# Key and query stacks built by TensorE selection matmuls, and state products of three heads in one matmul

## The chip, the cores and the metric

The kernel runs on the 8 cores of one Trainium2 chip. Each core computes one batch element of eight, with no exchange between cores. The metric is the device time of the slowest core, in microseconds (us). The kernel before was run three times: 195.6, 195.61 and 198.28 us, median 195.61.

## The reference

For each of 8 batch elements the reference makes 320 token rows of 512 numbers and runs one transformer layer on them.

```
K  = 2 * real(einsum("chn,hnl->chl", C * (exp(dtA) - 1) / A, exp(dtA * l)))   # 192 heads, 64 states, l = 0..511
h  = concat([K, txt])                        # (320, 512): 192 state rows, 128 text rows
x  = layernorm(h)
q, k, v = x @ Wq.T, x @ Wk.T, x @ Wv.T       # 32 query heads, 8 key heads, 16 wide
h  = h + softmax(q k^T / 4) v @ Wo.T + bo
x  = layernorm(h)
gate, up = silu(qlinear(x, w_gate)), qlinear(x, w_up)
h  = h + qlinear(gate * up, w_down)          # 512 -> 2048 -> 512
```

`qlinear` rounds its weights to -1, 0, 1 by their mean absolute value and its activations to 8 bits by the maximum of a row. So each weight matrix needs a sum of absolute values over all of it before it can be rounded.

## The kernel before

Nothing is planned by a library. Each of the five engine programs is written out in order, and semaphores tie them together: an engine runs its own list strictly in order and stops at each wait.

**State rows.** The sums over states are a matrix product by head: 32 coarse steps times 16 fine steps of time. VectorE makes the left factors SF in 8 chunks of 24 heads (`state_factor`, L284, two instructions a chunk: a cosine and a sine part), GpSimd makes the right factors T (L987), and for the chunks in `SUMMED` = 3 to 7 it also adds the two parts (L993), so that TensorE needs one term instead of two. TensorE multiplies them at L397: for each group of three heads and each term three float32 matmuls with 32 weight columns and 16 moving columns, each in its own 32-column strip of the array, into banks 4 and 5 (`KP`). The trace has two records for a float32 matmul, so 264 matmuls are 528 records. ScalarE copies the two halves to SBUF (`copy_kernel`, L773), TensorE turns them by 16 transposes (L406), ScalarE and VectorE copy the rows to `H0` (L796 to L798, L1213 to L1215), VectorE normalises them (L1227, L1228), TensorE transposes those (L431, L435).

**Projections.** `project(n)` (L413) makes keys (n = 0) and four pairs of key groups of queries (n = 1 to 4), four chunks of K each. The text columns are multiplied early (`TEXT`), the state columns at the end (`STATE`). Between them stands `keep_clock` (L376), float32 identity matmuls whose result nobody reads.

**Split and stack.** Scores need float32 accuracy from bfloat16 matmuls, so each projection is split into three bfloat16 parts: part 1 on ScalarE (L812), rest on VectorE (L1234), part 2 on ScalarE (L816), part 3 on VectorE (L1238), into `qp`. A stack of six blocks of 16 rows (96 rows, `KEY_BLOCKS`, `QUERY_BLOCKS`) then lets one bfloat16 matmul with 96 contracted rows sum six products of parts. In the kernel before, all stacks are made by DMA: SBUF to SBUF, six transfers of 80 KB for the keys and six for each of the four query stacks (L330 on SyncE's queue, four of the first query stack on GpSimd's, L1006).

**Attention.** One loop on TensorE over r = 0 to 54. In step r it makes two blocks of score rows (`rows(r)`, L467) whose maxima VectorE takes (L1248); ten steps later (`LAG`, n = r - 10) it makes the transposed scores of unit n (L496, L500), shifted by those maxima, and ScalarE takes the exponentials (L864, two a unit). From n = 6 on, TensorE multiplies values and exponentials (L518, L521). In r = 1 to 9 `keep_clock` matmuls stand in the loop, or, for r = 7 to 9 (`VALUES_AT`), the projection of the values (L445). The maxima are turned by TensorE (L483), split by VectorE (L1255, L1257) and put into the query stack by DMA (`shifts`, L337). After the loop follow the output projection (L548) and the feed-forward stage (L632, L653).

**Weights.** Absolute values are summed by ScalarE: gate and up in 8 instructions (L748), down in 16 (L758, places in `ABS_AT`). Rounding: gate three pieces on GpSimd (L998) and one on ScalarE (L768), up three on GpSimd (L1011) and one on ScalarE, down four on GpSimd (L1022). The down weights are loaded into the gate's raw slots as these come free (L320), on SyncE's queue, ahead of the stacks.

## Time and profile before

| What | Value |
|---|---|
| median of three runs | 195.61 us |
| the profiled execution's own time | 194.62 us |
| its span on the slowest core (core 3) | 192.7 us |
| spans of the eight cores | 188.3 to 192.7 us |
| TensorE matmul, VectorE, ScalarE, GpSimd busy | 135.9, 128.5, 122.5, 60.4 us |
| DMA traffic | 20.00 MB, mean 104 GB/s |

The span runs from the first to the last instruction; some 1.9 us of the execution lie around it. No engine is busy for more than 71% of the span, so stages have to be read one by one.

### The profile page before, as it was taken

How to read it: one execution, taken by the hardware profiler on the slowest of the kernel's cores; microseconds unless marked ns; L12 is line 12 of the kernel's file. 1: busy time of each engine (PE TensorE's matmuls, PEld its weight loads, DVE VectorE, ACT ScalarE, POOL GpSimd, SP SyncE). 2: the span in 40 equal slices, each digit the busy share in tenths (PEclk: the TensorE clock that was granted, in tenths of full speed). 3: DMA queues.
4: the chain of work that ended last, by engine and by line, in shares of the span. 5: the costliest groups of instructions: out<-in, count | busy, mean ns of one | idle time of the engine just before them, and what ended most of it. 6: DMA issues, size and time to landing. Idle time of an engine off the chain costs nothing.

```text
span 192.7 us, 3530 instructions; the slowest of 8 cores (188.3 to 192.7 us)
## 1 busy us (share of the span) xinstructions
PE 135.9 (71%) x1366; PEld 80.5 (42%) x1366; DVE 128.5 (67%) x267; ACT 122.5 (64%) x237; POOL 60.4 (31%) x72
## 2 busy tenths in 40 slices
PE   0004004646899930698899899899999999899970
PEld 0003003546899920487333433434434344345440
DVE  2999999967361430576886877965683848887740
ACT  4999999995534570594876757666554047678500
POOL 2002299995961400297069000000000322211000
PEclk9999999965559997579999999999999999999997
DMA  6899999940199999701200100000000000000030
GB/s 155 250 330 332 322 358 349 321 145 3 43 299 291 265 101 175 112 2 41 67 1 0 32 3 2 1 4 1 0 3 0 0 0 0 0 3 0 0 112 28
DMA packets 7794, 20.00 MB, mean 104 GB/s; under 512 B 1186, under 2 KB 4834, under 8 KB 5986
## 3 DMA queue, kind: packets, MB, share of 16 engines
q1 hardware_dynamic: 7586, 19.45, 36.0%
q0 software_dynamic: 192, 0.33, 1.6%
q8 instruction: 11, 0.18, 0.4%
q14 instruction: 5, 0.04, 0.1%
HBM read 16.49 MB, written 0.66 MB: 89 GB/s over the span
## 4 chain that ended last, share of the span: by engine, by line
PE 57%; ACT 15%; issue 7%; DMA 7%; DVE 6%; POOL 4%; POOLq 0%; DVEq 0%; ACTq 0%
PE banks L496 6%; PE banks L467 6%; PE banks L548 6%; PE banks L518 6%; PE banks L397 5%; DMA work<-work 5%; PE banks L413 4%; PE banks L521 3%; PE banks L632 3%; PE banks L653 3%; ACT work L719 3%; PE banks L376 2%; PE banks L500 2%; PE banks L636 2%; POOL work L981 2%
## 5 line engine op out<-in xcount | busy, mean ns | idle before, releaser
L1248 DVE TENSOR_REDUCE maxima<-banks 128x2 f32<-128x640 f32 x40 | 32.5, 817 | 8.8 <-PE banks L467 8.5
L467 PE MATMUL banks<-work 96*128 96x320 bf16 x80 | 19.0, 320 | 9.9 <-DMA work<-work 9.5
L864 ACT ACTIVATE raw_weights<-banks 128x320 f32<-128x320 f32 x40 | 16.0, 438 | 10.4 <-PE banks L496 7.1
L864 ACT ACTIVATE work<-banks 128x320 f32<-128x320 f32 x40 | 16.5, 438 | 7.1 <-PE banks L496 4.2
L376 PE MATMUL banks<-constants 128*128 128x128 f32 x44 | 9.0, 350 | 15.6 <-DVE moments L1113 15.6
L496 PE MATMUL banks<-work 98*128 98x320 bf16 x64 | 18.4, 304 | 2.0 <-DMA work<-attention_weights 0.8
L1027 POOL TENSOR_SCALAR row_scalars<-row_scalars 128x1 f32<-128x1 f32 x3 | 0.7, 230 | 50.3 <-DVE row_scalars L1319 50.3
L397 PE MATMUL banks<-work 128*32 128x16 f32 x528 | 10.6, 214 | 8.2 <-issue 6.5
L284 DVE TENSOR_TENSOR work<-work,banks 128x768 f32<-128x768 f32 x16 | 14.1, 942 | 2.2 <-PE banks L397 2.2
L748 ACT ACTIVATE quantised_weights<-raw_weights 128x2048 bf16<-128x2048 f32 x8 | 15.2, 1908 | 0.0
L376 PEld LDWEIGHTS banks<-constants 128*128 128x128 f32 x44 | 8.3, 262 | 16.2 <-issue 15.6
L632 PE MATMUL banks<-quantised_weights,raw_weights 128*128 128x512 bf16 x64 | 14.6, 379 | 0.6 <-DVE work L1366 0.5
L397 PEld LDWEIGHTS banks<-work 128*32 128x32 f32 x528 | 10.1, 156 | 8.9 <-issue 6.9
L413 PE MATMUL banks<-quantised_weights,attention_weights 128*128 128x128 f32 (+1 forms) x80 | 13.2, 334 | 0.0
L496 PEld LDWEIGHTS banks<-work 98*128 98x128 bf16 x64 | 5.9, 96 | 17.1 <-ACT work L864 6.8
L413 PEld LDWEIGHTS banks<-quantised_weights,attention_weights 128*128 128x128 f32 x80 | 12.9, 224 | 0.1
L467 PEld LDWEIGHTS banks<-work 96*128 96x128 bf16 x80 | 7.4, 102 | 12.7 <-DMA work<-work 9.7
L1234 DVE SCALAR_TENSOR_TENSOR work<-banks,work 128x320 f32<-128x320 f32 x5 | 2.5, 490 | 14.8 <-ACT work L812 14.8
L548 PE MATMUL banks<-attention_weights,raw_weights 128*128 128x512 f32 x24 | 12.0, 609 | 0.0
L874 ACT ACTIVATE raw_weights<-banks,row_scalars 128x512 f32<-128x512 f32 x10 | 6.8, 682 | 5.5 <-PE banks L632 4.6
L1022 POOL TENSOR_SCALAR quantised_weights<-raw_weights,inverse_weight_scales 128x2048 int16<-128x2048 f32 x4 | 7.8, 1971 | 7.6 <-DVE inverse_weight_scales L1169 7.6
L1011 POOL TENSOR_SCALAR quantised_weights<-raw_weights,inverse_weight_scales 128x2048 int16<-128x2048 f32 x3 | 5.9, 1974 | 13.4 <-DVE work L1238 13.4
(228 smaller groups left out, 310.6 us busy)
## 6 DMA issues: line engine op xcount, KB each, us to landing
raw_weights<-w_gate SPq DMA_DIRECT2D x4, 1024.0 KB, 12.8
raw_weights<-w_up SPq DMA_DIRECT2D x4, 1024.0 KB, 24.7
raw_weights<-w_down SPq DMA_DIRECT2D x4, 1024.0 KB, 9.9
work<-work SPq DMA_DIRECT2D x26, 80.0 KB, 6.3
attention_weights<-wq SPq DMA_DIRECT2D x1, 1024.0 KB, 18.6
attention_weights<-wo SPq DMA_DIRECT2D x1, 1024.0 KB, 30.1
out<-raw_weights SPq DMA_DIRECT2D x2, 256.0 KB
quantised_weights<-params SPq DMA_DIRECT2D x1, 384.0 KB, 4.4
```

The source lines that it names most:

```text
L284: return tt(SF[k % RING][u].rearrange("p g (j a q) -> p (g j) a q", j=HJ, a=NP), (cosq, sinq)[u][:, c, :].unsqueeze(2).to_broadcast(shape) ...
L376: mm(to[:, 0:128], ident, ident, start=True, stop=True)
L397: ins = mm(KP[NA * j:NA * j + NA, CH * k + i, :], SF[k % RING][u][:, i, NA * j:NA * j + NA], T[:, HJ * (CH * k + i) + j, :], start=(u == 0 ...
L413: ins = mm(bank[PROJ[n]][:, tokens], w, xT[:, c, tokens], start=(c == 0), stop=(c == FC - 1))
L467: ins = mm(bank[R0 + 2 * (r % 2) + k][:, 0:SEQ], qsf[p][0:KR, 128 * t:128 * t + 128], ks[0:KR, 2 * p + t // 10, :], start=True, stop=True)
L496: ins = mm(o, ks[0:KR + 2, g, 128 * (u // 2):128 * (u // 2) + 128], qs[g // 2][0:KR + 2, GRP * (g % 2) + 2 * (u % 2) + h, :], start=True, ...
L518: ins = mm(o, vt[:, ch, g, :], pr[p % 2][:, 2 * gp + ch, j, :], start=(ch == 0), stop=False)
L548: return mm(bank[OUTB[t]], a, wo[:, pair, :], start=(pair == 0), stop=(pair == PAIRS - 1))
L632: ins = mm(bank[b[n % 2]], xqT[t % 2][:, c, :], w[:, c, 512 * n:512 * n + 512], start=(c == 0), stop=(c == FC - 1))
L748: A(junk, raw_slot[slot], ACT.Abs, accum_out=acc[:, m, r:r + 1]).then_inc(s_abs, 1)
L864: A(dst, bank[h][:, 0:SEQ], ACT.Exp).then_inc(s_e, 1)
L1248: v.reduce_max(mx[:, 2 * r:2 * r + 2], ps[:, k:k + 2, 0:SEQ], axis=AX.X).then_inc(s_mr, 1)
```

## The change

- **State products.** The three heads of a group are multiplied in one float32 matmul: 96 weight columns, 48 moving columns (`SF[k][u][:, i, :]` against `T` of three heads). Of the 3 by 3 blocks of the result only the diagonal ones are used; `copy_kernel` picks them out of banks 3 to 6 in three copies a call (chunks 0-1 and 2-3 on ScalarE; 4-5, 6 and 7 on VectorE). `SUMMED` is chunks 3 to 6 instead of 3 to 7.
- **Stacks.** The key stack and the first query stack are made by 16 "spreads", one for each key head and each of the eight heads of query projection 1. A spread is three bfloat16 matmuls (128 rows contracted, 96 weight columns, 320 moving) of a 0/1 matrix with the three parts, summed in bank 6 or 7, and a copy to the stack, 15 on ScalarE and one on VectorE. The matrices are a new input, 128 by 2304 words, loaded behind the other inputs. Stacks 2, 3 and 4 of the queries are still made by DMA, in the order 2, shifts(0), 3, 4. The four transfers on GpSimd's queue are gone.
- **Order.** Spreads 0 to 2 stand ahead of the loop, 3 to 15 in r = 0 to 11 (`SPREAD_AT`). Of projection 3 the state columns, and all of projection 4, are made in r = 1 to 7. The values come at r = 12 to 14, the `keep_clock` matmuls in the loop and around the state projections are gone.
- **Weights.** Four of the 16 sums of down stand ahead of the copies of the normalised rows, two behind them, the other ten in n = 2 to 11. Gate is rounded by GpSimd (pieces 1 to 3) once the gate's own sums are in, and by ScalarE (piece 0); up wholly by GpSimd, behind the residual additions, when all spreads and stack 4 are in. The down scale comes at step 25 of the loop instead of 15. Down pieces are loaded in the order 1, 2, 0, 3.

```diff
-                            for j in range(HJ):
-                                ins = mm(KP[NA * j:NA * j + NA, CH * k + i, :], SF[k % RING][u][:, i, NA * j:NA * j + NA], T[:, HJ * (CH * k + i) + j, :],
-                                         start=(u == 0), stop=(u == terms - 1))
+                            ins = mm(products[:, i, :], SF[k % RING][u][:, i, :], T[:, heads, :].rearrange("p h b -> p (h b)"), start=(u == 0), stop=(u == terms - 1))
...
+        def copy_kernel(copy, k0, n):
+            first = SUM_BANKS[k0 % len(SUM_BANKS)]
+            for j in range(HJ):
+                rows = slice(NA * j, NA * j + NA)
+                src = ps[rows, first:first + n, 0:CH * HJ * NB].rearrange("p k (i x) -> p k i x", i=CH)[:, :, :, NB * j:NB * j + NB]
+                dst = KC[rows, :, CH * k0:CH * (k0 + n)].rearrange("p b (k i) -> p b k i", k=n)
+                ins = copy(dst, src.rearrange("p k i b -> p b k i"))
+            return ins
...
+                def spread(i):
+                    kind, h = SPREAD[i]
+                    n, matrices = (0, spread_k) if kind == "k" else (1, spread_q)
+                    if i == 0:
+                        pe.wait_ge(s_sel, 16)
+                        pe.wait_ge(s_ws, 2)
+                    pe.wait_ge(s_q3, n + 1)
+                    if i >= 2:
+                        wait_spread(pe, i - 2)
+                    if i == 11:
+                        pe.wait_ge(s_nm, 2)
+                    for part in range(3):
+                        ins = mm(spread_bank(i), matrices[:, h, part, :], qp[n][:, part, :], start=(part == 0), stop=(part == 2))
+                    ins.then_inc(s_sp, 1)
...
                def rows(r):
-                    if unit == 0:
-                        if p == 0:
-                            pe.wait_ge(s_qp, 16 * len(QUERY_BY_POOL))
-                        pe.wait_ge(s_qs[p], 16 * (TERMS if p else TERMS - len(QUERY_BY_POOL)))
+                    if p == 0:
+                        wait_spread(pe, 2 + (256 * r + 255) // SEQ)
+                        if r == GU:
+                            wait_spread(pe, 1)
+                    elif unit == 0:
+                        pe.wait_ge(s_qs[p], 16 * TERMS)
+                        wait_spread(pe, 9 + 2 * p)
...
-                pe.wait_ge(s_ks, 16 * TERMS)
+                for i in range(3):
+                    spread(i)
...
+                    for i in SPREAD_AT.get(r, ()):
+                        spread(i)
+                    if r in PROJECT_AT:
+                        m, chunks = PROJECT_AT[r]
+                        ...
+                        ins = project(m, STATE if m == 3 else slice(0, SEQ), chunks)
...
-                    elif 1 <= r < 2 * GU:
-                        keep_clock(bank[0], 2)
...
+                    if n in (0, 1):
+                        copy_spread(14 + n)
+                    if n == VALUES_AT + 3 - LAG:
+                        copy_values()
+                    if 2 <= n < 2 + ABS_PARTS * PIECES - ABS_EARLY[1]:
+                        down_abs_sum(ABS_EARLY[1] + n - 2)
```

## Rows read from the trace of the kernel before

**Rows 1.** Page: DMA tenths in 40 slices of 4.8 us; chain shares by engine.
```profile
DMA  6899999940199999701200100000000000000030
...
PE 57%; ACT 15%; issue 7%; DMA 7%; DVE 6%; POOL 4%; POOLq 0%; DVEq 0%; ACTq 0%
```

**Rows 2.** Chain of waits, 32 to 88 us: start us, length us, what.
```profile
32.70 3.93 PE banks L397 x206
36.62 4.38 issue
...
50.35 0.59 ACT quantised_weights L773
50.98 2.77 PE banks L406 x16
53.75 6.27 PE banks L413 x40
...
61.49 1.50 PE banks L413 x8
...
68.14 10.37 DMA work<-work
...
80.39 0.85 PE banks L376 x4
...
86.21 0.45 PE banks L376 x4
86.65 0.27 PE banks L467 x2
86.93 1.02 PE banks L445 x8
```

**Rows 3.** Windows: length, busy (count) per engine, PEclk granted, DMA share, GB/s.
```profile
68.10:78.50 10.40, 0.97 (x9) 0.78 (x7) 1.26 (x3) 2.94 (x10) 0.00 (x0) 0.80 1.18 145
78.50:84.50 6.00, 5.52 (x23) 4.29 (x24) 4.00 (x6) 5.35 (x12) 3.64 (x2) 0.50 0.28 49
84.50:91.10 6.60, 5.79 (x49) 5.18 (x47) 5.22 (x8) 3.72 (x12) 5.92 (x5) 0.99 0.10 23
91.00:97.90 6.90, 5.92 (x37) 2.61 (x37) 5.55 (x12) 6.16 (x14) 0.00 (x0) 1.00 0.22 57
97.90:111.10 13.20, 12.47 (x103) 5.14 (x103) 10.41 (x22) 8.91 (x22) 7.81 (x4) 1.00 0.05 12
```

**Rows 4.** Timeline of all engines: start, length us, engine, line, what, [idle before <-releaser].
```profile
37.88 5.38 POOL L993 TENSOR_TENSOR work<-work 128x768 f32<-128x768 f32 x3 [0.42 <-DVE work L284]
57.77 0.53 DVE L1228 TENSOR_SCALAR work<-mixed_rows,moments,rstd 64x512 f32<-64x512 f32 x1
63.48 12.84 SPq L330 DMA_DIRECT2D work<-work  x20
65.92 0.49 DVE L1238 TENSOR_TENSOR work<-work 128x320 bf16<-128x320 f32 x1 [0.52 <-ACT work L816]
80.86 5.87 POOL L1011 TENSOR_SCALAR quantised_weights<-raw_weights,inverse_weight_scales 128x2048 int16<-128x2048 f32 x3 [13.40 <-DVE work L1238]
86.45 1.69 SPq L337 DMA_DIRECT2D work<-attention_weights  x2
```

**Rows 5.** Timeline of single engines, 90 to 96 us, same columns.
```profile
90.82 1.28 ACT L864 ACT_TABLE_LOAD   x1
91.10 0.30 PE L496 MATMUL banks<-work 98*128 98x320 bf16 x1 [0.81 <-DMA work<-attention_weights]
92.11 3.83 ACT L864 ACTIVATE work<-banks 128x320 f32<-128x320 f32 x9
```

**Rows 6.** Groups by line: busy us, mean ns of one | idle before.
```profile
L284 DVE TENSOR_TENSOR work<-work,banks 128x768 f32<-128x768 f32 x16 | 14.1, 942 | 2.2 <-PE banks L397 2.2
L758 ACT ACTIVATE quantised_weights<-raw_weights 128x512 bf16<-128x512 f32 x16 | 9.9, 618 | 0.0
L1248 DVE TENSOR_REDUCE maxima<-banks 128x2 f32<-128x640 f32 x40 | 32.5, 817 | 8.8 <-PE banks L467 8.5
```

More of the change, by code:

```diff
@@ L48 @@
 LAG = 10
+SPREAD = [("k", 0), ("k", 1)] + [("q", h) for h in range(KVH)] + [("k", h) for h in range(2, KVH)]
+SPREAD_BY_DVE = 1
+SPREAD_AT = {0: (3, 4), 1: (5,), 2: (6,), 3: (7,), 4: (8,), 5: (9,), 6: (10,), 7: (11,), 8: (12,), 9: (13,), 10: (14,), 11: (15,)}
+PROJECT_AT = {1: (3, (0, 1)), 2: (3, (2, 3)), 4: (4, (0,)), 5: (4, (1,)), 6: (4, (2,)), 7: (4, (3,))}
 WEIGHT_UNITS = (6, 7, 8, 9, 10, 11)
@@ L59 @@
 RESIDUAL_UNIT = 42
[L60 to L61 removed]
+SCALE_DOWN = 5
+DOWN_ORDER = (1, 2, 0, 3)
 ABS_PARTS = 4
[L64 to L66 removed]
+ABS_EARLY = (4, 6)
+VALUES_AT = 12
 TAIL_CLIPS = 4
@@ L196, in program @@
         qp = [ua.take(3, SEQ, dt=BF16) for _ in range(4)]
+        up_free = Area(qwt, 2 * HID + HID // 2, 3 * HID // 2)
+        qp.append(up_free.take(3, SEQ, dt=BF16))
+        spread_words = 2 * KVH * 3 * KR // 2
+        spread_at = up_free.at
+        spread_k, spread_q = [up_free.take(KVH, 3, KR, dt=BF16) for _ in range(2)]
+        spreads = qwt[:, spread_at:spread_at + spread_words]
         rr = [ua.take(SEQ) for _ in range(2)]
@@ L341, in _ @@
                 for part in range(3):
-                    stack(0, part)
-                    stack(1, part)
-                for n in (2, 3):
-                    for part in range(3):
-                        stack(n, part)
+                    stack(2, part)
                 shifts(0)
+                for part in range(3):
+                    stack(3, part)
                 for part in range(3):
@@ L427, in _ @@
                 project(3, TEXT)
+                pe.wait_ge(s_ws, 1)
+                total(1, 2, bank[6])
                 pe.wait_ge(s_xb, 1)
@@ L781, in _ @@
                 nc.scalar.copy(xT[:, :, SEQ:], v[:, :, 64:128]).then_inc(s_xT, 1)
-                abs_sum(1, 0, q_piece[0][1])
-                abs_sum(1, 1, q_piece[0][2])
-                abs_sum(1, 2, q_piece[0][3])
-                copy_kernel(0)
-                abs_sum(1, 3, q_piece[0][1])
-                copy_kernel(1)
-                for r in range(GATE_BY_POOL, PIECES):
-                    round_weights(0, r)
+                act.wait_ge(s_k, 2)
+                copy_kernel(nc.scalar.copy, 0, 2).then_inc(s_kc, 1)
+                abs_sum(1, 0, q_piece[2][3])
+                act.wait_ge(s_k, 4)
+                copy_kernel(nc.scalar.copy, 2, 2).then_inc(s_kc, 1)
+                abs_sum(1, 1, q_piece[0][0])
+                abs_sum(1, 2, q_piece[2][3])
+                abs_sum(1, 3, q_piece[0][0])
+                round_weights(0, 0)
                 def rows_out(b0, n):
@@ L995, in _ @@
                 pool.wait_ge(s_ws, 1)
-                pool.wait_ge(s_abs, 2 * PIECES)
-                for r in range(GATE_BY_POOL):
+                pool.wait_ge(s_abs, PIECES)
+                for r in range(1, PIECES):
                     g.tensor_scalar(q_piece[0][r].bitcast(I16), raw_slot[r], inv[:, 0:1], 1.0, ALU.mult, ALU.mult).then_inc(s_gp, 1)
@@ L1017, in _ @@
                 tt(H0[0:64, 1, :], H0[0:64, 1, :], bias[0:64], ALU.add).then_inc(s_rb, 1)
+                pool.wait_ge(s_ws, 2)
+                pool.wait_ge(s_sp, len(SPREAD))
+                pool.wait_ge(s_qs[PAIRS - 1], 16 * TERMS)
+                for r in range(PIECES):
+                    g.tensor_scalar(q_piece[1][r].bitcast(I16), raw_slot[PIECES + r], inv[:, 1:2], 1.0, ALU.mult, ALU.mult).then_inc(s_up, 1)
                 pool.wait_ge(s_ws, 3)
-                pool.wait_ge(s_pj, 5)
+                pool.wait_ge(s_vp, 1)
                 for r in range(PIECES):
@@ L1288, in _ @@
                         maximum(r)
-                    if r == 0:
-                        part3(4)
+                    if r in splits:
+                        split, n = splits[r]
+                        split(n)
                     if r == GU * SCALE_DOWN - 1:
@@ L1467 @@
     chunks = lambda w: np.ascontiguousarray(w.reshape(-1, 128, w.shape[1]).transpose(1, 0, 2))
+    spread = np.zeros((128, 2, KVH, 3, KR), np.uint16)
+    for side, blocks in enumerate((KEY_BLOCKS, QUERY_BLOCKS)):
+        for part in range(3):
+            for k in blocks[part]:
+                for e in range(D):
+                    for h in range(KVH):
+                        spread[KVH * e + h, side, h, part, D * k + e] = 0x3F80
+    spread = spread.reshape(128, -1).view(f32)
     consts = np.zeros((128, NCONST), f32)
@@ L1489 @@
         "consts": consts,
+        "spreads": spread,
         "wq": chunks(wq_rows[:, order].T),
```

179 lines of the change are left out of this document (93 added, 86 removed).

## The prediction

> **What bounds the kernel now.** I read the chain of waits first. TensorE holds 57% of it, DMA 7%, "issue" 7% [rows 1]. Along the stretch from 32 to 88 us three things stand out [rows 2]. The state products (L397) run 206 records in 3.93 us, 19 ns each, then TensorE stands 4.38 us on "issue" with 82 records of a chunk left whose factors are ready. Then come 16 transposes and 40 records (20 matmuls) of text projection. Last, the split is over and a DMA of 10.37 us ends the wait for the first `rows`. The window of that wait shows all engines nearly idle and the DMA engines full at only 145 GB/s [rows 3]: small packets behind the down weights, 20 issues one after the other in 12.84 us [rows 4]. From 78.5 us on the loop runs at half clock (PEclk 0.50) until 84.5, then at 0.99, with float32 filler between the rows [rows 2, 3]. From the first exponential, at 92.11 [rows 5], six units take 5.3 us, 0.88 each, with TensorE and ScalarE both nearly full; later ones take 1.32 each, with ScalarE busy 8.9 of 13.2 us [rows 3]. The profiled execution took 194.62 us (span 192.7), 1.0 below the median of the runs, 195.61; I sum against the former and add 1.0.
>
> **State products.** 264 matmuls of 32 by 16 columns become 96 of 96 by 48. No row has that shape. Below, the price of one is two records at the 19 ns of now, 0.04 us [rows 2]; above, the float32 identity matmul of 128 by 128 at half clock, two in 0.85 us, 0.425 each (0.225 at full clock) [rows 2]. Nearest is L406, 96 moving columns at 2.77 / 16 = 0.173 us in one record; here it is half the columns in two. I take 0.17: 2.8 us for a chunk of two terms, 1.4 for one. From 32.7: chunks 0 to 2 end at 41.1, 3 at 42.5, 4 at 43.9, a total of 0.5, 5 at 45.8, 6 at 47.2, 7 at 50.0. The factors are in time: VectorE makes a chunk in 2 x 0.94 [rows 6], GpSimd's sums take 5.38 / 3 = 1.8 each from 37.9 [rows 4], the fourth and now last ending near 45.1. Three copies of the last chunk cost about the 0.59 of today's one [rows 2], so the transposes start at 50.6 instead of 50.98: gain 0.4. At 0.04 the sum of GpSimd binds instead and they start near 46.8.
> The 4.38 us of issue fall away in this sum, since TensorE takes 384 instructions here (a weight load and a matmul for each record) instead of 1056. What the Trainium skill says (Runtime: NRT & Kernel Launch, Instruction fetch mechanics) is that instructions come in blocks of 256 and that crossing a block is "mostly hidden". The trace disagrees if the stall is a fetch: it stands where the DMA engines are full with weights. If such a stall stayed whole, the sum would end 4.4 us higher.
>
> **Projections.** The text part loses projection 4: 16 matmuls at 6.27 / 20 = 0.31 are 5.0 us; a weight total of 0.5 moves behind them. TensorE reaches the normalised rows at 50.6 + 2.8 + 5.0 + 0.5 = 58.9, where it was 60.0; VectorE has them at 58.3 - 0.4 [rows 4], so TensorE still is last. The filler ahead of the state projections lay beside ScalarE's copies, worth nothing. Four down sums (4 x 0.62 [rows 6]) stand on ScalarE before those copies; their piece is loaded about 3.6 us sooner than now, as gate no longer waits for up's sums, and ScalarE is idle there, so nothing. State projections start at 60.4, a gain of 1.1.
>
> **Stacks.** The second part 3 ends at 66.41 [rows 4], 4.9 us behind the first state projection; now at 65.3. Then on ScalarE part 1 and a copy (0.43 each, the exponential's price at this shape [rows 5]), and the copy of spread 2 after its 0.40 on TensorE (three bf16 matmuls of 320 columns, 0.27 / 2 each [rows 2]): some 1.3 us beyond the split, first rows at 66.6 instead of 78.5. Gain 11.9. The matrices (1.2 MB) come behind the last weights, when the DMA engines are idle (tenths 0 and 1, 43 to 53 us [rows 1]), 15 us and more before their use: nothing, and if the cover went, 4 us. GpSimd's four issues go; it waited there anyway (13.40 idle [rows 4]).
>
> **r = 0 to 9.** Before, first rows to first exponential took 92.11 - 78.5 = 13.6 us. Now TensorE has 10 rows (2.7), 11 spreads (4.4), projection 3 (4 x 0.375 = 1.5), projection 4 at 320 columns (4 x 0.62 = 2.5), a transpose (0.3): 11.4 us at full clock. VectorE has 10 maxima at 0.82, five splits at 0.49, the shifts 0.55: 11.2. ScalarE 11 copies, five splits at 0.45, the table load 1.28: 8.5 [rows 4 to 6]. The three hand over to each other (two spread banks, projection 3 before part 1, maxima before shifts), and the shifts take 4.4 us from VectorE's last to the score (86.7 to 91.10 [rows 4, 5]). I take 13.2, a gain of 0.4; the bounds are 11.4 and, at half clock, 22. SyncE issues six transfers of stack 2 before shifts(0) and six of stack 4 before shifts(1): 3.9 us each at 12.84 / 20, over before either is ready.
>
> **n = 0 to 11.** The displaced work lands here. Units 0 and 1 get a copy each on ScalarE: 0.9. Units 2 to 4 get the values (1.02 each [rows 2]) on TensorE beside 0.53 of its own, and a down sum (0.61) on ScalarE beside 0.85: 1.55 a unit instead of 0.88, 2.0 more. Unit 5 gets a sum and the copy of the values, 1.1. Units 6 to 11 get a sum in ScalarE's gap, 1.46 instead of 1.32: 0.9. Together 4.9; bounds 2 (all beside other work) and 11 (sums, copies and values end to end). Up is rounded wholly by GpSimd, 4 x 1.97 [rows 4], after stack 4 lands near 86; ScalarE asks for it at n = 10, near 95. Cover gone, each us late costs one. The down scale, later by ten steps, still leaves GpSimd 20 units. Nothing after n = 12 changes.
>
> **Sum.** 0.4 + 0.7 + 10.8 + 0.4 - 4.9 = 7.4 us: profiled 187.2, median 188.2.
>
> **Rivals.**
> 1. *Wide matmuls bind (slower).* All 96 are on the path once TensorE is last, so 0.01 us each costs 0.96. Break-even is 0.17 + 0.077 = 0.25 us; from 0.29 the kernel is slower by 2%. If load and streaming do not overlap, half clock gives 0.425 x 96 / 128 = 0.32: +14, 202 us. For it: the clock is at 0.5 in such sparse stretches. Against: L406 costs 0.17. Chance 0.09.
> A rule that speaks this way is in the Trainium skill (TensorE: Matmul & The Clock Gate, What picks the tile position and the paragraph on what overlaps): a weight load overlaps a running matmul only in another row group, and 32-wide products belong in separate column tiles. Another (TensorEngine Tiling (Array Packing), Instruction Overhead) says that a matmul of one column takes as long as one of 60, by which 96 would cost little more than a third of 264. No row here shows either.
> 2. *The row steps stay at half clock.* Without filler, TensorE waits for copies between spreads, the granted clock stays at 0.50 as from 78.5 to 84.5 [rows 3], and the stage is near 21 us: +8, 196 us, no change. Against: its work is dense before and in it. Chance 0.08.
> 3. *Displaced work comes whole.* Units 0 to 11 cost 11 instead of 4.9: 194.5 us. The coupling of ScalarE and TensorE through two score banks speaks for some of it. Chance 0.10.
> 4. *The front is freed too.* Full clock and no stall start the transposes at 47: 3.5 less, 184.7. Chance 0.20.
> 5. *The change misses its aim*: the shifts or stack 2 still wait for a crowded queue. Six transfers instead of 24 and an earlier down load speak against it. 3 us, 191. Chance 0.10.
> My forecast: 0.43.
>
> **Numbers.** 188.2 us. The range 183.5 to 194.6 takes in cases 3 to 5 and the bounds of the matmul price to 0.24; it leaves out 1 and 2 and some tail. A measurement here tells 2% (3.9 us, below 191.7 or above 199.5) from no change. Faster: forecast, 4, most of 5: 0.75. Within 2%: 2, 3: 0.16. Slower 0.09.
>
> **What would show it.** The first L467 at 66 to 67 us without a DMA wait; L397 with 192 records at 85 ns and no long issue ahead of it; PEclk at 0.9 or more from there to the first exponential near 80; the twelve units after it in some 18 us instead of 13; ScalarE the releaser of L496 in units 2 to 11. An L397 above 0.25 us a matmul, or PEclk 0.5 in the row steps, makes it wrong.

## The result and the profile of the changed kernel

The change made the kernel slower: 203.75 us median against 195.81 of the kernel before beside it, a ratio of 1.0446 [1.0372, 1.0521]. The forecast was 188.2, with a range to 194.6, so the prediction was wrong. The profiled execution took 202.95 us (span 201.1, core 6). From the page of the kernel after: granted clock in 40 slices of 5.0 us, the chain's shares, the costliest group of TensorE, its transposes of the text ahead of it, and the DMA issues of the stacks (count, KB each, median us to landing).

```profile
PEclk9999999999999999999699999999999999999998
...
PE 64%; ACT 17%; DVE 6%; issue 5%; POOL 4%; DMA 2%; POOLq 0%; DVEq 0%; ACTq 0%
...
L434 PE MATMUL banks<-work 128*96 128x48 f32 x192 | 31.1, 360 | 1.6 <-POOL work L1061 1.6
...
L416 PE MATMUL banks<-constants,work 128*128 128x128 f32 x4 | 1.1, 435 | 12.3 <-DVE work L1254 12.3
...
work<-work SPq DMA_DIRECT2D x12, 80.0 KB, 2.9
```

DMA fell from 7% of the chain to 2% [rows 1] and TensorE's share rose from 57 to 64. The chain of waits shows where:

```profile
33.53 20.69 PE banks L434 x128
...
54.56 10.33 PE banks L434 x64
...
65.85 2.77 PE banks L442 x16
...
74.58 1.58 PE banks L449 x8
...
80.94 0.45 PE banks L518 x2
...
95.20 0.77 ACT work L932 x2
```

The wide products (L434) take 20.69 us for the first 64 matmuls (two records each), 0.323 us apiece, and 31.1 in all; the 4.38 us of issue of [rows 2] are gone. The transposes start at 65.85, where the prediction had 50.6 and the kernel before 50.98 [rows 2]. Behind them nearly every stretch is as forecast: transposes to state projections 8.73 us (forecast 9.8), these to the first rows 6.36 (6.2; before 17.0, with the DMA wait of [rows 2]), first rows to first exponential 14.26 (13.2). On this pair of cores the stacks save 10.7 us, and the products lose 15. The gain is that large because the slowest core of the kernel before was the worst in this stretch too: its other cores took 13.9 to 15.4 us from state projections to first rows, all cores of the kernel after 6.4.

### The profile page after: what moved, and what is told of

Read it like the earlier page. It is cut to its first block, busy times and chain, and to the rows that moved or that the text cites. A ratio compares the mean times of both kernels' runs of the same rounds, so it can differ in the third digit from the quotient of the medians.

```text
span 201.1 us, 2913 instructions; the slowest of 8 cores (199.6 to 201.1 us)
## 1 busy us (share of the span) xinstructions
PE 156.5 (78%) x1034; PEld 99.2 (49%) x1034; DVE 132.1 (66%) x277; ACT 126.6 (63%) x255; POOL 58.6 (29%) x68
## 4 chain that ended last, share of the span: by engine, by line
PE 64%; ACT 17%; DVE 6%; issue 5%; POOL 4%; DMA 2%; POOLq 0%; DVEq 0%; ACTq 0%
PE banks L434 15%; PE banks L604 5%; PE banks L518 5%; PE banks L552 5%; PE banks L449 5%; PE banks L574 5%; PE banks L698 3%; PE banks L719 3%; ACT work L785 2%; PE banks L577 2%; PE banks L496 2%; PE banks L556 2%; PE banks L702 2%; PE banks L480 2%; DMA quantised_weights<-params 2%
## 5 line engine op out<-in xcount | busy, mean ns | idle before, releaser
L434 PE MATMUL banks<-work 128*96 128x48 f32 x192 | 31.1, 360 | 1.6 <-POOL work L1061 1.6
L434 PEld LDWEIGHTS banks<-work 128*96 128x96 f32 x192 | 30.9, 280 | 2.0 <-POOL work L1061 2.0
L932 ACT ACTIVATE raw_weights<-banks 128x320 f32<-128x320 f32 x40 | 15.9, 441 | 9.3 <-PE banks L552 6.1
L932 ACT ACTIVATE work<-banks 128x320 f32<-128x320 f32 x40 | 16.8, 438 | 7.2 <-PE banks L552 5.1
L518 PE MATMUL banks<-work 96*128 96x320 bf16 x80 | 18.1, 309 | 0.6 <-ACT work L880 0.5
L408 PE MATMUL banks<-constants 128*128 128x128 f32 x8 | 2.0, 438 | 16.4 <-DVE moments L1184 16.4
L1088 POOL TENSOR_SCALAR quantised_weights<-raw_weights,inverse_weight_scales 128x2048 int16<-128x2048 f32 x4 | 7.8, 1976 | 23.4 <-DMA work<-quantised_weights 23.4
L449 PE MATMUL banks<-quantised_weights,attention_weights 128*128 128x128 f32 (+2 forms) x72 | 13.2, 333 | 0.6 <-ACT quantised_weights L868 0.6
L449 PEld LDWEIGHTS banks<-quantised_weights,attention_weights 128*128 128x128 f32 x72 | 11.0, 208 | 0.8 <-ACT quantised_weights L868 0.7
L1093 POOL TENSOR_SCALAR quantised_weights<-raw_weights,inverse_weight_scales 128x2048 int16<-128x2048 f32 x4 | 7.8, 1976 | 11.2 <-DVE inverse_weight_scales L1240 11.2
L416 PE MATMUL banks<-constants,work 128*128 128x128 f32 x4 | 1.1, 435 | 12.3 <-DVE work L1254 12.3
L698 PEld LDWEIGHTS banks<-quantised_weights,raw_weights 128*128 128x128 bf16 x64 | 6.0, 97 | 8.6 <-DVE work L1439 1.4
L823 ACT ACTIVATE quantised_weights<-raw_weights 128x512 bf16<-128x512 f32 x16 | 10.0, 628 | 0.0
## 6 DMA issues: line engine op xcount, KB each, us to landing
quantised_weights<-spreads SPq DMA_DIRECT2D x1, 1152.0 KB, 15.5
```

The source lines that it names most:

```text
L434: ins = mm(products[:, i, :], SF[k % RING][u][:, i, :], T[:, heads, :].rearrange("p h b -> p (h b)"), start=(u == 0), stop=(u == terms - 1))
L449: ins = mm(bank[PROJ[n]][:, tokens], w, xT[:, c, tokens], start=(c == 0), stop=(c == FC - 1))
L518: ins = mm(bank[R0 + 2 * (r % 2) + k][:, 0:SEQ], qsf[p][0:KR, 128 * t:128 * t + 128], ks[0:KR, 2 * p + t // 10, :], start=True, stop=True)
L698: ins = mm(bank[b[n % 2]], xqT[t % 2][:, c, :], w[:, c, 512 * n:512 * n + 512], start=(c == 0), stop=(c == FC - 1))
L823: A(q_piece[2][3][:, cut], raw_slot[piece][:, cut], ACT.Abs, accum_out=acc[:, 2, k:k + 1]).then_inc(s_abs, 1)
L932: A(dst, bank[h][:, 0:SEQ], ACT.Exp).then_inc(s_e, 1)
```

## The experiments

Ratios are to the kernel before, run beside each; times of one study differ from another's by about 1 us, so differences below 1 us are only read within one study or from stage times in a trace.

### What one wide matmul costs, and at which clock

TensorE alone with 32 matmuls of each shape (`m_shapes`), filler of 128 by 128 between the shapes:

```
for i in range(32): mm(o(i, 96, 48), w(i, 96), x(i, 48), ...)     # then 96x16, 32x48, 64x48, 128x48, 96x96, 128x128,
warm(16)                                                          # three tiles of 32x16, of 32x48, bf16 96x48
```

> A kernel of TensorE matmuls alone (nothing of the reference is computed): groups of 32 float32 matmuls of one shape each, every group behind 16 matmuls of 128x128x128, the whole list twice. The changed kernel took 0.323 us for one of 96 weight columns and 48 moving columns (20.69 us for 128 records). Theory W (the weight load sets the price): it grows with weight columns and hardly with moving ones: 96x16 costs 0.32 as 96x48 does, 64x48 about 0.21, 32x48 about 0.11, 128x48 0.43. Theory S (load and streaming one after the other): 96x16 about 0.2, 96x48 0.32, 96x96 over 0.45. Rival E (surroundings: half clock or other engines in the memories): 96x48 costs 0.08 to 0.17 here, alone and behind dense work. In three column tiles, 32x16 three times costs 0.117 as in the kernel before; 32x48 three times, if the weight load of separate tiles overlaps, less than 0.2.

Chain of waits; L51 is 96 weight columns by 48 moving, L57 32 by 48, L60 64 by 48, L63 128 by 48, L66 96 by 96:

```profile
26.47 5.40 PE banks L51 x64
...
47.77 2.84 PE banks L57 x64
...
54.38 3.86 PE banks L60 x64
...
62.01 9.56 PE banks L63 x64
...
77.61 5.44 PE banks L66 x64
```

96 by 48 costs 5.40 / 32 = 0.169 us, and 96 by 96 the same 0.170: the moving columns do not matter between those two. What matters is the weight columns: 32, 64 and 96 give 0.089, 0.121 and 0.169, all at a granted clock of 1.00. (L63, with 128, ran at a mean granted clock of 0.72, so its 0.299 is no price at full clock.) By the Trainium skill (TensorE: Matmul & The Clock Gate, Step-by-step: what each phase is for) the time of a weight load goes with the column count, not the rows. These three rows agree on the columns; no run here varies the rows. Rival E held, then: 0.17 is the right price of the product at 2.4 GHz, and the kernel after paid nearly twice that. A second run asked for the price after idleness, and for how long a stream holds the clock (`m_clock`: 64 products straight after the input DMA, L49; filler, L44; 160 products, L52; filler; 96 of 96 by 96, L55; filler; 96 of 96 by 16, L58).

> TensorE matmuls alone again (nothing of the reference is computed), longer groups: 64 of 96x48 with TensorE idle before, then 160 of 96x48, 96 of 96x96, 96 of 96x16 and 96 bf16 of 96x48, each behind 64 of 128x128x128. In the first shapes run 96x48 took 0.169 us, 0.52 of the 0.323 in the changed kernel. Theory C (the changed kernel's products all ran at 1.2 GHz though the profile's clock row says 1.00 there, as it does before the first change it records): the first 64 take 0.32 each, 20.6 us, with PEclk 1.00 shown; the 160 start at 0.169. If such a stream does not hold the clock, they end at 0.32 and PEclk shows the fall. Rival M (memories shared with VectorE, GpSimd, ScalarE and DMA): the first 64 cost 0.17, as nothing else runs here.

```profile
13.00 20.68 PE banks L49 x128
...
50.13 27.16 PE banks L52 x320
...
122.29 26.60 PE banks L58 x192
```

Window of the first stream, same columns as [rows 3] without ScalarE: length, busy of TensorE, its loads, VectorE, GpSimd, granted clock, DMA share, GB/s.

```profile
12.80:33.00 20.20, 20.00 (x125) 20.03 (x126) 0.05 (x1) 0.00 (x0) 1.00 0.09 21
```

The first 64 take 20.68 us, 0.323 each, to a hundredth the 20.69 of the kernel after; 160 behind dense filler take 27.16, 0.170 each. The slow price is 1.9 times the fast one, so I read it as the lower of the two levels, 1.2 GHz; the clock rows do not say so, and the reading rests on prices. By it, TensorE, idle for 13.0 us before, starts this stream at 1.2 GHz and stays there for all of it, though it is busy throughout, and after the filler it keeps 2.4 GHz for 27 us of the same stream. The profile's own clock says 1.00 in both cases. Theory C held. Nothing else runs here, so rival M, the other engines' use of the memories, is out. The Trainium skill (TensorE: Matmul & The Clock Gate, Seeing it yourself) warns "Don't fully trust per-event HAM data" (HAM is its name for the clock gate); the trace agrees, 1.00 beside records at twice their price. Shape matters too: L58, with 16 moving columns, started raised and fell. Its mean is 0.277 each, with a granted clock of 0.88 in its first 5.6 us and 0.50 in the rest, where 64 records in 10.0 us are 0.313 a matmul.

### Products alone and stacks alone

`e2_wide_alone`: the kernel before with only the wide products (its copies still take the old places, so the state rows hold wrong blocks).

```diff
-for j in range(HJ):
-    ins = mm(KP[NA * j:NA * j + NA, CH * k + i, :], SF[k % RING][u][:, i, NA * j:NA * j + NA], T[...])
+ins = mm(bank[4 + k // 4][0:HJ * NA, ...], SF[k % RING][u][:, i, :], T[:, heads, :]...)
```

> The kernel before with the wide state products alone: one float32 matmul of 96x48 for three heads into banks 4 and 5, copies to SBUF as before (so the state rows hold wrong blocks), SUMMED still chunks 3 to 7, DMA stacks as before. 88 matmuls at 0.323 are 28.4 us from 32.7, plus a total: the transposes at about 62 instead of 51. Theory P: 195.8 + 11 = 207 us, as nothing behind them can take the loss in. Rival: part of it is hidden, as the down weights are loaded by then and the DMA stacks no longer meet them: the stack wait falls from 10.4 to some 6 us, 203 us.

Ratio 1.0616 [1.0374, 1.0858], 206.46 us. Chain:

```profile
33.28 20.69 PE banks L397 x128
...
54.32 7.77 PE banks L397 x48
```

The same 0.323 us, with nothing else of the change present. The transposes start at 62.74, and the run is near theory P's 207; the DMA wait of the stacks fell from 10.37 to 7.70 us, where the rival counted on some 6. `e1_tiled` is the reverse: the kernel after with products in three tiles of 32 by 16, as before.

```diff
-ins = mm(products[:, i, :], SF[k % RING][u][:, i, :], T[:, heads, :]..., ...)
+for j in range(HJ):
+    ins = mm(products[NA * j:NA * j + NA, i, NB * j:NB * j + NB], SF[k % RING][u][:, i, NA * j:NA * j + NA], T[:, HJ * (CH * k + i) + j, :], ...)
```

> The changed kernel with the state products alone undone: three float32 matmuls of 32x16 in three column tiles for each group of three heads, written to the diagonal blocks, everything else as changed. Theory P (the wide matmuls are the whole loss): the transposes of the state rows start near 51 us instead of 65.85, the rest keeps its distances, time 203.75 - 14.5 = 189 us, below the kernel before. Rival Q (part of the loss lies in the order of the rest): 193 or more. Should the instruction-fetch stall of 4.4 us still be there, the transposes start near 51; if it goes, near 48.5.

192.33 us, ratio 0.989 [0.9847, 0.9932]: faster than the changed kernel and than the one before, but 3 us above what was expected. Chain:

```profile
37.36 4.38 issue
...
44.21 1.96 issue
```

The stall of [rows 2] is back, and a second one stands behind it, 1.96 us here. The kernel before has that one too, 1.42 us at 43.48. The matrices come while this goes on (issued at 30.52 in the kernel after, landed 15.5 us later, and not in the idle stretch that the prediction gave them), so `e8_late_matrices` loads them behind the first piece of down:

```diff
-sp.dma_start(spreads, I["spreads"]).then_inc(s_sel, 16)
 ...
+load_down(DOWN_ORDER[0])
+sp.dma_start(spreads, I["spreads"]).then_inc(s_sel, 16)
```

> e1_tiled with the 0/1 matrices loaded behind the first down piece, at some 51 us, instead of behind the last inputs at 30.5. In e1_tiled TensorE stands 3.1 us on issue at 43.6 us, where the kernel before stood 1.4. Theory F (instruction fetch queues behind the matrices' transfer): that stall falls to 1.4 us, the transposes start 1.6 us sooner, 190.7 us. Rival: the stall has nothing to do with that transfer, 192.3 us.

```profile
43.42 1.42 issue
...
51.62 13.03 DMA raw_weights<-w_down
```

The second stall is 1.42 us here, as in the kernel before, and 1.96 to 3.61 in the other tiled runs with the matrices at their place. That is what theory F said of the stall, and it speaks for instruction fetch behind data. Its forecast of the time, 190.7, missed: down comes later, ScalarE's sums of it stand ahead of its copies, and the run took 195.35 us, 1.0028 [0.9993, 1.0064]. Full DMA engines are not the whole of it. In `m_shapes` the tiled form (L73, three tiles of 32 by 16), in the second pass of its list, stalls too, with a DMA share of 0.04 ahead of the stall and 0.00 in it:

```profile
202.94 1.76 PE banks L73 x156
204.70 1.86 issue
```

So a stream of such short records stalls on issue by itself, and the crowded DMA engines go with longer stalls. That it is the fetch of instructions is an argument; no trace here names it.

### The clock raised ahead of the products

`e4_filled`: the kernel after, whole, with 26 float32 identity matmuls ahead of the products.

```diff
+pe.wait_ge(s_ba, 2)
+keep_clock(bank[3], 18)
 pe.wait_ge(s_xbt, 1)
 ... (four text transposes)
+keep_clock(bank[3], 8)
```

> The changed kernel with 26 more float32 identity matmuls ahead of the state products, 18 as soon as the state sines are there (some 23 us) and 8 behind the text transposes; nothing else differs. Theory C: the products start at 2.4 GHz and cost 0.17 each, 2.7 us for a chunk of two terms, the transposes start near 50 instead of 65.85, time 203.75 - 15 = 189 us; if the clock falls again on the way, something between, with more than 0.17 from there on. Rival M: no change, 203 to 204 us.

189.01 us, ratio 0.9708 [0.9631, 0.9785]: faster than both. Timeline of TensorE (start, length, ..., [idle before]):

```profile
23.29 6.92 PE L408 MATMUL banks<-constants 128*128 128x128 f32 x36 [5.23 <-ACT work L804]
...
30.85 1.95 PE L408 MATMUL banks<-constants 128*128 128x128 f32 x16
33.12 11.05 PE L437 MATMUL banks<-work 128*96 128x48 f32 x128 [0.32 <-POOL work L1064]
...
50.80 1.51 PE L445 MATMUL banks<-constants,quantised_weights 96*64 96x96 f32 x16 [0.97 <-DVE quantised_weights L304]
```

Three things are to be seen. The product costs 11.05 / 64 = 0.173. The transposes start at 50.80, where the prediction's own sum put them (50.6). And they take 1.51 us, not the 2.77 of L406 [rows 2], a ratio of 1.83: the row from which the prediction took its 0.173 was itself at half clock, and one record of it, not two. `e14_filler_late` keeps only the last 8:

> e4_filled with only the 8 filler matmuls that stand directly ahead of the products, without the 18 ahead of the text transposes. Theory C (it is what TensorE did before the products that sets their clock, and the short filler is not enough work to raise it): wide matmuls at 0.323 us, 203.7 us, perhaps some 1 us more for filler in the way. Rival: eight dense float32 matmuls straight ahead are enough, and the 18 bought nothing: 0.173 us each, 189.0 us. Between: the clock rises part of the way through the products, some at 0.323 and the rest at 0.173, and the time lies between in that proportion.

190.32 us, ratio 0.9787 [0.9755, 0.982]. Chain:

```profile
31.86 3.41 PE banks L408 x16
35.27 11.59 PE banks L436 x128
```

The rival held. The eight run at the half price (0.43 each, against 0.24 in `e4_filled`), the products start 2.2 us later, and they cost 0.181 on average over the first 64, so that most of them ran at full clock. The 18 buy a start on time, not the clock.

`e11_tiled_filled` puts the same 26 ahead of the tiled form:

> e1_tiled (three tiled matmuls of 32x16 for each group) with the same 26 filler matmuls as e4_filled. At 2.4 GHz the shapes run has 0.067 to 0.073 us for three tiled matmuls and 0.169 for the wide one. Theory F (the tiled form is bound by fetching its 1056 instructions, not by the clock): the stalls on issue of 4.1 and 3.1 us stay, 191 to 192.5 us, slower than e4_filled's 189.0. Rival C (the clock alone decides): the loop shortens as in e4_filled and by more, 187 us or less.

193.96 us, ratio 0.9969 [0.9941, 0.9997].

```profile
33.67 1.20 PE L438 MATMUL banks<-work 128*32 128x16 f32 x96 [0.32 <-POOL work L1065]
...
40.92 2.48 PE L438 MATMUL banks<-work 128*32 128x16 f32 x127 [4.71 <-issue]
46.78 2.03 PE L438 MATMUL banks<-work 128*32 128x16 f32 x102 [3.38 <-issue]
```

The raised clock gains nothing for this form: its first records take 12.5 ns instead of 19, and 8.1 us of issue stand between its pieces, where `e1_tiled` has 6.3. The Trainium skill (Runtime: NRT & Kernel Launch, Instruction fetch mechanics) calls the crossing of an instruction block "mostly hidden". With 384 instructions of products the trace agrees (no issue above 0.05 us among them); with 1056 it does not, if these stalls are fetches. `e10_ordered` took up what `e4_filled` still waits for in front of the transposes (chunk 7 summed by GpSimd, gate's first piece rounded later, down sums in another order):

> e4_filled (the changed kernel with 26 filler matmuls ahead of the products) with three changes of order: chunk 7 summed by GpSimd too (SUMMED 3 to 7), gate piece 0 rounded by ScalarE behind the copies of the normalised rows instead of ahead of the state rows, and the down pieces in the order 1, 2, 3, 0 with twelve instead of ten of their sums in the loop. In e4_filled the last chunk's two terms take 2.7 us of TensorE, of which one goes (1.35), and the rounding of 2.0 us stands on the chain at 49.9 us. Theory: both lie on the path to the state projections, 189.0 - 1.5 = 187.5 us. Rival: ScalarE's abs sums of up (until 49.9 us) or the later down load hold it, 189 us or more.

190.17 us, ratio 0.9793 [0.9709, 0.9877]: no gain, as the rival said. Transposes come 0.5 us sooner, at 50.33, and ScalarE then waits 2.79 us for a down piece ahead of the copies that the state projections need.

### What the displaced work costs in units 0 to 11

The stage from the first exponential (L932) to the transposes by token (L589) grew from 15.0 to 20.2 us on the slowest cores, and the prediction charged 4.9. Three runs take a part of the displaced work away. `e5_short_sums` is the tiled form with ten sums of down over 16 of their 512 columns (the later expectations say 128; the edit is the same in all of them, and a sum is 512 wide); `e12_values_cut` is `e4_filled` with values from one of four chunks; `e13_both_cut` is both, on `e4_filled`.

```diff
+if k >= ABS_EARLY[1]: cut = slice(cut.start, cut.start + 16)      # e5, e13
-for c in range(FC):                                              # e12, e13
+for c in range(1):
```

> e1_tiled (state products undone) with the ten down sums of n = 2 to 11 taken over 16 columns instead of 512 (their sum, and so the down scale, is wrong). My forecast priced the displaced work in n = 0 to 11 at 4.9 us, of which the sums' part is 0.9 in units 6 to 11 and 0.3 to 0.6 in units 2 to 5. If that holds: 192.3 - 1.5 = 191 us. Rival (the sums are the whole of it): 187.5 us. Rival (TensorE alone sets the pace): 192 us.

> e4_filled with the values projected from one of their four chunks of 128 (the values are wrong), so 3 matmuls instead of 12 in steps 12 to 14, each 0.22 to 0.25 us. e5_short_sums showed 0.2 us for the down sums in the loop. If the values are what makes units 0 to 5 longer than before (11.2 us instead of 5.8), nearly all of the 2.1 us of TensorE comes back: 187 us. Rival (the hand-over between ScalarE's copies, exponentials and TensorE sets the pace there): under 1 us, 188.2 us or more.

> The kernel after with TensorE filler as in e4_filled (189.0 us), the values taken from one of their four chunks (as in e12_values_cut, 189.5 us) and the ten sums of down in the loop over 16 of their 128 columns (as in e5_short_sums, which gave 0.2 us on the tiled form); values and down scale are not the reference's. Theory G: sums on ScalarE and values on TensorE cover for each other in units 2 to 5, so that either cut alone gave nothing and both together free the 3 us that the prediction charged for them: about 186.0 to 186.8 us. Rival: what sets the pace of these units is the hand-over between the two score banks (scores, two exponentials, and back), with the displaced copies, and neither sums nor values stand in it: 188.6 to 189.3 us.

192.14 us (0.9841 [0.9743, 0.9939]); 189.51 (0.9703 [0.9627, 0.9779]); 189.12 (0.973 [0.9684, 0.9777]). None gave anything back in the time of the run, and it looked like the hand-over between the two score banks. The windows from the first exponential on, on the slowest core, say otherwise (columns as in [rows 3]). First `e4_filled`, then `e13_both_cut`:

```profile
81.00:83.00 2.00, 1.09 (x7) 0.79 (x8) 0.44 (x2) 1.48 (x5) 0.00 (x0) 1.00 0.46 123
83.00:85.00 2.00, 2.00 (x12) 1.52 (x10) 1.67 (x3) 1.95 (x5) 0.00 (x0) 0.62 0.46 124
85.00:87.00 2.00, 2.00 (x11) 1.59 (x11) 0.21 (x1) 0.64 (x3) 0.19 (x1) 0.53 0.21 51
```

```profile
81.50:83.50 2.00, 2.00 (x9) 1.35 (x8) 1.02 (x2) 1.17 (x3) 0.00 (x0) 0.50 0.50 133
```

With less work TensorE fell to 0.50 for 12 us (every window from 81.5 to 93.5), so that a `rows` pair took 0.53 us instead of 0.27: on this core the cut was paid for by the clock. The slowest core alone misleads, though. The same stage on single cores of the profiled executions, one line each, first the kernel after on core 0, `e12_values_cut` on core 7, then `e13_both_cut` on core 3 and, the slowest, core 5:

```profile
96.23:115.11 18.88, 17.00 (x135) 8.69 (x135) 11.22 (x19) 17.49 (x52) 7.82 (x4) 1.00 0.13 34
...
81.24:98.94 17.70, 15.23 (x117) 6.69 (x117) 11.22 (x19) 16.97 (x53) 7.82 (x4) 1.00 0.13 35
...
80.76:98.49 17.73, 15.24 (x117) 6.68 (x117) 11.30 (x19) 14.19 (x53) 7.82 (x4) 1.00 0.14 35
79.52:101.59 22.07, 20.30 (x117) 8.78 (x117) 11.47 (x19) 14.57 (x53) 7.82 (x4) 0.69 0.11 28
```

Five of the eight cores of the kernel after stay at 1.00 and take 18.9 us, the other three 20.2. Core 3 of `e13_both_cut` is at full clock by its prices too: its two records of a `rows` pair take 0.43 us together, as against 0.74 on core 5. At 1.00 the cut values give 1.2 us back and the cut sums nothing more; `e5_short_sums` takes 18.85 at 1.00, so the sums cost nothing there. In `e13_both_cut` seven cores take 17.7 to 18.2 us, and the eighth, at 22.1, sets the time of the run.

Even the whole kernel has 4 us at 0.5 to 0.6 on its slowest core, behind 1.40 us in which TensorE waits for ScalarE's table load (`e4_filled`):

```profile
81.49 0.31 PE L555 MATMUL banks<-work 98*128 98x320 bf16 x1 [1.40 <-ACT work L935]
```

Three runs hold the clock: six identity matmuls in that wait (`e15_held_in_units`, on `e4_filled`), the same with the sums cut (`e17_sums_cut_held`), and with both cut and two more in each of the next five steps (`e16_both_cut_held`).

```diff
+if r == LAG:
+    pe.wait_ge(s_mr, r)
+    keep_clock(bank[R0 + 2 * ((r + 1) % 2)], 6)
```

> e4_filled (189.0 us) with six more float32 identity matmuls in step 10 of the loop, behind scores(0, 1) and the spread, where TensorE stands idle for 1.40 us while ScalarE loads the table for the exponentials; they go to the row banks that the next step uses. Theory H: that idle time is what lowers the granted clock from about 83 to 87 us (0.62 and 0.53 in the two windows of 2 us there), and the 3.8 us of work done in it would take 1.9 at full clock; ScalarE, busy 17.7 of the 20.4 us of the stage, takes back a part: 187.2 to 188.2 us, with the windows of the stage at 1.00. Rival: ScalarE and the hand-over set the pace of these units, and the clock in them costs nothing: 188.8 to 189.4 us, the same 20.4 us from the first exponential to the transposes by token.

> e15_held_in_units with the loop's sums of down over 16 of their 128 columns (the down scale is not the reference's); the values whole. It removes about 0.3 to 0.4 us of ScalarE's time from each of units 2 to 11, 3 to 4 us in all. If ScalarE bounds the stage once the clock is held: 2 to 3.5 us below e15_held_in_units. If the values on TensorE bound units 2 to 5 and only units 6 to 11 are freed: 0.5 to 1.5 us below it. If neither: the same as it.

> e13_both_cut (189.1 us; values from one of four chunks, loop sums of down over 16 of 128 columns, so both are not the reference's) with six filler matmuls in step 10 and two in each of steps 11 to 15. Theory G2 (the cuts gave nothing because TensorE's clock fell to 0.50 without the values, 0.69 over the stage): with the clock held, the stage from the first exponential to the transposes by token takes near the 15.0 us of the kernel before plus the two copies, 16 to 17.5 instead of 22.1, and the run 184.0 to 186.0 us. Rival G1 (the hand-over of the score banks sets the pace at either clock): 188 us or more.

187.76 us (0.9595 [0.9529, 0.9661]); 188.13 (0.9607 [0.9533, 0.9681]); 187.43 (0.9577 [0.9492, 0.9663]). Theory H held: the stage of `e15_held_in_units` takes 18.9 us instead of 20.3 and is at 1.00 throughout, on all eight cores. With the sums cut it is the same, 18.85, the third of the cases named for `e17_sums_cut_held`. The ranges of G2 and G1 were both missed, 187.43 with a stage of 18.5 us, and this run cannot choose between them: its ten filler matmuls in the steps 11 to 15 are 2.3 us of TensorE's time at the 0.225 of [rows 2], and the nine cut matmuls of the values had been 2.2 (L483: 3.3 us in `e15_held_in_units`, 1.2 here), so TensorE's load was not cut in it. The cores of `e13_both_cut` at 1.00 are the better test. Windows of `e15_held_in_units`, and the chain of `e16_both_cut_held`:

```profile
83.20:85.20 2.00, 1.95 (x16) 1.50 (x15) 1.62 (x3) 2.00 (x6) 0.00 (x0) 1.00 0.49 131
...
87.20:89.20 2.00, 2.00 (x16) 1.39 (x14) 0.88 (x2) 1.63 (x5) 1.37 (x1) 1.00 0.00 0
```

```profile
84.60 0.78 SPq L371
...
85.42 2.92 DMA work<-attention_weights
...
88.39 0.32 PE banks L555
```

In the whole kernel TensorE is full until the last values matmul. In `e16_both_cut_held` the chain goes through the second group of shifts, which SyncE issues only behind the six transfers of stack 4, though they are computed at 83.4 (in `e15_held_in_units`); TensorE, with its filler, is busy for 2.95 of the 3.00 us before that score. Core 3 of `e13_both_cut`, without filler there, shows that wall by itself, at the first score of unit 5:

```profile
86.94 0.31 PE L555 MATMUL banks<-work 98*128 98x320 bf16 x1 [0.71 <-DMA work<-attention_weights]
```

Moving the shifts ahead of stack 4:

```diff
+shifts(1)
 for part in range(3): stack(4, part)
-for g in range(1, KVH):
+for g in range(2, KVH):
```

> e15_held_in_units (187.8 us) with the two transfers of the second group of shifts issued ahead of the six of stack 4. They can then start at 83.4 instead of 84.6. Theory S (the late shifts hold scores(5, 0) at 88.5): that step comes about 1.2 us earlier, 186.4 to 186.9 us. Rival W (with values, copies and sums whole, TensorE is itself full until the last values matmul at 88.7, and the shifts are only a wall just behind it): 0 to 0.4 us, 187.4 to 187.9 us.

> e16_both_cut_held (187.4 us; values from one of four chunks, loop sums of down over 16 of 128 columns) with the same move. If the shifts are the wall that was left when values and sums were cut, scores(5, 0) comes at 86.9 to 87.3 instead of 88.4 and the run takes 185.9 to 186.5 us. If they are not, 187.2 to 187.8 us.

Both were wrong by 5 us: 192.57 (0.9885 [0.9792, 0.9979]) and 192.7 us (0.988 [0.9801, 0.996]). Chain of `e18_shifts_first`:

```profile
89.19 2.72 DMA work<-quantised_weights
...
94.05 5.87 POOL quantised_weights L1095 x3
...
99.95 0.45 ACT raw_weights L939
```

SyncE now waits for the shifts until 83.38 before it issues stack 4 (84.99 instead of 80.74). Stack 4 lands later, GpSimd's rounding of up waits for it (it started at 92.10 instead of 87.83), and the exponentials that go into up's raw buffers wait for that. It is the cover that the prediction named ("each us late costs one"), gone. So `e20_shifts_by_pool` leaves stack 4 in its place and has GpSimd, idle there, issue the two transfers:

> e15_held_in_units (187.8 us) with the two transfers of the second group of shifts issued by GpSimd, which stands idle there, instead of SyncE behind stack 4, which keeps its place. They start at 83.4 instead of 84.6. Theory S (the late shifts hold scores(5, 0) at 88.5): it comes about 1 us earlier, 186.5 to 187.1 us. Rival W (values, copies and spreads keep TensorE itself busy until the last values matmul at 88.7): scores(5, 0) stays at 88.3 to 88.6, 187.4 to 188.0 us.

187.78 us, ratio 0.9654 [0.9597, 0.9711], the time of `e15_held_in_units`; the transfers start at 83.77 and unit 5's first score is still at 88.66. Rival W held: in the whole kernel it is TensorE's own work.

## Why the prediction was wrong, by its steps

**State products: the wrong step.** "I take 0.17" was the term, and with it the clock at which the 96 matmuls would run. The size of one matmul at full clock was right (0.169 alone, 0.173 in `e4_filled`), and how it was reached was not: it came from L406, which at 1.51 us against 2.77 is shown to have run at half clock, and as one record, and "half the columns in two" counted moving columns where weight columns set the price. Two errors of about a factor of two cancelled, by luck, to a figure that holds only at 2.4 GHz, and by its price this stretch is at 1.2. All 96 are on the path: 96 x (0.323 - 0.17) = 14.7 us of the 15.6 between 203.75 and 188.2; another 0.8 is that the start of the profiled run came later by so much. It was rival 1, 202 us, given 0.09. Its 0.32 scaled 0.425 at half clock by the weight columns, and that held; its other condition, that load and streaming do not overlap, did not, as 48 and 96 moving columns cost the same. The sentence against it, "L406 costs 0.17", was the same misread row. The way to see it: TensorE's last work ahead of the products has 12.3 us of idle time before it (L416, and L384 in the kernel before), so the engine comes to them cold. The clock rows could not decide it, since in the kernel before L406 takes 2.77 us on core 1, where they say 1.00, and on core 3, where they say 0.50 (one window of each, columns as in [rows 3]):

```profile
51.00:53.70 2.70, 2.61 (x17) 2.62 (x17) 1.29 (x4) 2.66 (x5) 2.70 (x3) 1.00 0.12 21
...
51.00:53.70 2.70, 2.70 (x17) 2.70 (x18) 1.29 (x4) 2.66 (x4) 2.70 (x3) 0.50 0.57 167
```

Two sums were off besides, without weight: 16 matmuls at 0.17 are 2.7 us and not 2.8, and the chances of the forecast, 4 and 5 are 0.73 together, those of 2 and 3 0.18, where "Numbers" has 0.75 and 0.16.

**Issue.** That the stall falls away with 384 instructions held (none after, 4.38 before). With the tiled form it stays whole (`e1_tiled`, 4.38), and the one behind it grows.

**Projections and stacks held, but for the clock on two cores.** In `e4_filled`, which removes the wrong term alone, transposes come at 50.80 (50.6), state projections at 58.81 (60.4; the transposes and the text projections are at full clock too), first rows at 66.76 (66.6), first exponential at 81.00 (79.8 by the prediction's sum). The run takes 189.0 us against 188.2. State projections to first rows took 7.95 us, not 6.2: behind an idle wait of 1.17 us for the normalised rows the clock falls once more (window 58.8 to 61.0 at 0.67), and the chain has 16 records of the projection in 4.56 us, 0.285 each, where the kernel after has 0.198. So the first rows came on the forecast time because two misses cancel: the projections started 1.6 us early and took 1.75 longer. No run filled that gap, but the cores of this one settle it. Only cores 2 and 6 took 7.95; the other six took 6.35 to 6.40 at 1.00. Core 0, then core 2:

```profile
59.87:66.22 6.35, 5.56 (x33) 4.87 (x34) 2.76 (x6) 3.98 (x12) 3.17 (x3) 1.00 0.63 227
...
58.81:66.76 7.95, 7.24 (x34) 6.55 (x34) 2.85 (x6) 4.12 (x12) 3.25 (x3) 0.79 0.59 200
```

**Rows steps held within 1.1 us.** Rival 2 did not come: no half clock there, 14.26 us against 13.2.

**Units 0 to 11: right sum, wrong parts.** 4.9 forecast, 5.2 measured on the slowest cores (20.2 less 15.0), 3.9 at a held clock (18.9 less 15.0), so the closeness of the sum is in part luck. Forecast were 2.9 in units 0 to 4 and 2.0 behind. Measured, from first exponential to the first score of unit 5 and from there to the transposes by token: 4.0 and 11.0 before, 8.65 and 11.6 after, 7.3 and 11.6 in `e15_held_in_units`. So units 0 to 4 cost 4.65, 1.35 of it the clock, and the rest 0.6, not 2.0: the ten sums lie in ScalarE's gaps (cut, they gave nothing at 1.00). A step that the total hid also missed: "over before either is ready" is false for the six transfers of stack 4, which end 1.2 us after the second shifts are computed. It costs nothing only because TensorE is busy as long.

**Left open**: why a busy stream of this shape doesn't raise the clock, and how the 3.3 us that units 0 to 4 cost at full clock divide. The values are 1.1 us of them at least (from the first exponential to the first score of unit 5 it is 7.3 us in `e15_held_in_units` and 6.2 on core 3 of `e13_both_cut`, where the shifts then bind) and the sums nothing; the copies of the spreads, the hand-over of the banks and that wall were not parted.

## What to carry to other kernels

Price a new matmul from rows whose clock you know: compare the same row at both levels, and don't trust the page's clock ahead of its first change. A stream of small float32 matmuls is better begun on an engine that was kept busy; eight dense filler matmuls straight ahead were worth 13 us here, and six in a known idle gap 1.3. When a part of the work is cut out as an experiment, look first whether the clock moved, and on which cores: a cut that gave nothing in the time of the run had halved TensorE's clock for 12 us on one core, while the stage was 1.2 to 2.2 us shorter on the other seven. And filler that holds the clock in an experiment must not put back the work that was cut.

## What the hardware showed that was not expected

- A stream of 96 by 48 float32 products, 192 records without a gap to speak of, ran 31.1 us at the price of 1.2 GHz; raised by filler first, a stream of the same shape kept 2.4 GHz for 27 us. 96 by 16 and 128 by 48 lost it though just as busy (0.277 and 0.299 a matmul, granted clock 0.58 and 0.72).
- 96 moving columns cost no more than 48 behind a float32 load of 96 columns (0.170 and 0.169); three tiles of 32 by 16 together cost 0.067, stalls on issue aside.
- Cores that run the same program in the same execution differ in their clock: the same stage of the kernel after took 18.9 us at 1.00 on five cores and 20.2 on three, with 4 us of it at 0.50 to 0.67.
- The same 80 KB stack transfers that waited 10.4 us behind the down weights [rows 2] land in 2.9 us on a quiet queue.
- With filler at both places (`e15_held_in_units`, 187.8 us) the changed kernel takes 4% less than the one before and 8% less than without it.
